# Rows of the edge gather fetched one at a time, a period of 16 groups ahead, by SyncE and ScalarE

**Profiler page.** The page is one execution under the profiler, slowest core; times in us unless marked ns, Lnnn a source line. Parts: engine busy times, 40 slices in busy tenths (PEclk is TensorE's granted clock), DMA queues, the critical chain, the costliest instruction groups (busy, mean ns, idle before and its releaser), DMA issues. The chain is left out here.

```text
span 8336.5 us, 116638 instructions
## 1 busy us (share of the span) xinstructions
PE 4902.4 (59%) x24909; PEld 3906.9 (47%) x24910; DVE 4741.3 (57%) x12098; ACT 1665.3 (20%) x7006; POOL 5128.3 (62%) x5417
## 2 busy tenths in 40 slices
PE   3433333333346666666666666666666666779994
PEld 2333333333334444444444444444444444749994
DVE  7822222222225777777777777777777777664445
ACT  3500000000002111111111241111111112653331
POOL 0077777777762777777777427777777774015552
PEclk9999999999995777777778777778777777569997
DMA  5411111111113555555555335555555553312226
GB/s 183 169 26 26 26 26 26 26 26 26 26 23 114 132 133 133 132 133 132 133 133 132 83 112 133 132 133 133 133 133 132 133 133 90 127 52 70 70 70 215
DMA packets 490309, 833.99 MB, mean 100 GB/s; under 512 B 121931, under 2 KB 334536, under 8 KB 483590
## 3 DMA queue, kind: packets, MB, share of 16 engines
q0 software_dynamic: 232576, 551.37, 25.3%
q1 hardware_dynamic: 244372, 269.09, 10.8%
q10 hardware_dynamic: 13298, 12.80, 0.4%
HBM read 750.73 MB, written 82.11 MB: 100 GB/s over the span
## 5 line engine op out<-in xcount | busy, mean ns | idle before, releaser
L708 POOL DMA_INDIRECT gat_rows<-gat_table,gat_idx x3328 | 3151.4, 947 | 1062.9 <-issue 892.5
L772 PE MATMUL gat_ps_sum<-gat_msg,gat_hot 128*128 128x260 f32 x6656 | 2378.8, 519 | 1099.5 <-DVE feat L791 1097.7
L772 PEld LDWEIGHTS gat_ps_sum<-gat_msg,gat_hot 128*128 128x128 f32 x6656 | 1630.6, 257 | 1469.5 <-DVE gat_msg L825 1120.8
L708 POOL DMA_INDIRECT gcn_rows<-gcn_table,gcn_idx x1664 | 1570.0, 944 | 857.8 <-issue 506.8
L772 PE MATMUL gcn_ps_sum<-gcn_rows,gcn_hot 128*128 128x64 f32 x3328 | 809.2, 425 | 1294.6 <-issue 945.3
L772 PEld LDWEIGHTS gcn_ps_sum<-gcn_rows,gcn_hot 128*128 128x128 f32 x3328 | 740.6, 327 | 1363.2 <-issue 1363.2
L791 DVE SCALAR_TENSOR_TENSOR feat<-gcn_ps_sum,in_first,feat 128x64 f32 x416 | 118.1, 284 | 1637.4 <-PE gcn_ps_sum L772 1637.4
L815 DVE TENSOR_TENSOR gat_logit<-gat_rows,gat_near 128x16 f32<-128x16 f32 x832 | 148.3, 178 | 1098.9 <-DMA gat_rows<-gat_table,gat_idx 1090.9
L757 PEld LDWEIGHTS gat_ps_near<-gat_tab,gat_hot_t 128*128 128x128 bf16 x6656 | 268.3, 101 | 886.4 <-issue 743.6
L757 PE MATMUL gat_ps_near<-gat_tab,gat_hot_t 128*128 128x24 bf16 x6656 | 311.8, 178 | 536.5 <-DVE gat_hot L803 533.9
L803 DVE TENSOR_TENSOR gat_hot<-gat_count,mod_t 128x512 f32<-128x512 f32 x832 | 566.2, 681 | 0.1
(11 more groups left out here) (302 smaller groups left out, 6476.9 us busy)
## 6 DMA issues: line engine op xcount, KB each, us to landing
gat_mod<-mod_rows SPq DMA_DIRECT2D x832, 128.0 KB
gi_mods<-mod_rows SPq DMA_DIRECT2D x52, 1024.0 KB, 4.6
gat_rows<-gat_table,gat_idx POOLq DMA_INDIRECT x3328
gcn_rows<-gcn_table,gcn_idx POOLq DMA_INDIRECT x1664, 2.4
gat_table<-feat SPq DMA_DIRECT2D x28, 910.0 KB, 4.2
mix_rows<-y_rows SPq DMA_DIRECT2D x98, 256.0 KB, 5.1
ffi_xr<-in_x_dram SPq DMA_DIRECT2D x24, 512.0 KB, 3.8
z_rows<-ffi_z SPq DMA_DIRECT2D x24, 512.0 KB, 4.8
```

The lines of the kernel that those rows point to most:

```text
L708: pool.indirect_dma_start(B["rows"][:, c, k, :], None, table, bass.IndirectOffsetOnAxis(ap=B["idx"][:, c, k:k + 1], axis=0)).then_inc(rows ...
L772: mm = pe.matmul(B["ps_sum"][b][:, 0:width], B["hot"][:, j, k, :], rhs, start=(k == 0), stop=(k == CH - 1))
```

**Old kernel.**

- median of 3 runs: 8336.83 us (8332.78 to 8337.14)
- the profiled execution: 8338.22 us, its span 8336.5 us, mean granted TensorE clock 0.841
- busy share of the span: POOL 62%, PE 59%, DVE 57%, PEld 47%, ACT 20%
- GCN edge stage (POOL's first to last gather): 397.0 to 2472.8 us
- first GAT edge stage: 2619 to about 4710 us
- second GAT edge stage: about 4914 to 6994 us
- L708, POOL's indirect DMAs: 1664 in the GCN stage, 3328 in the two GAT stages, 4721.4 us busy in all

**Computes.**

```python
x, src, dst                      # 12500 x 256, 212500, 212500
h = relu(gcn_conv(layernorm(x)))            # 64 wide
h = batch_norm(h)
h = gat_conv(h)                             # 4 heads of 64 = 256 wide
h = elu(batch_norm(h))
h = gat_conv(h); h = elu(batch_norm(h))     # 256 wide
x = x + h
x = x + ffn(layernorm(x))                   # 8 experts, the best 2 for each row

def gcn_conv(x, src, dst, W, b, n):
    h = x @ W
    return segment_sum(h[src] * norm[:, None], dst, n) + b

def gat_conv(x, src, dst, W, a_src, a_dst, b, n):
    h = (x @ W).reshape(n, 4, 64)
    e = leaky_relu(alpha_s[src] + alpha_d[dst], 0.2)
    w = exp(e - segment_max(e, dst, n)[dst])
    att = w / segment_sum(w, dst, n)[dst]
    return segment_sum(att[:, :, None] * h[src], dst, n) + b
```

**Patch.** A period of AHEAD = 16 groups is introduced. In each period, group 16n + 16 + 2 of every edge stage gets its last chunk (k = 3) from SP and not from POOL; in the GCN stage group 16n + 16 + 9 gets its last chunk from ACT in the same way. That helper works in three steps, with its own buffers `ahead_idx` (the 128 indices, on one partition) and `ahead` (the 128 rows), each twice:

- `bring`, 16 turns ahead: one DMA loads the chunk's 128 indices from `src` in DRAM.
- `fetch`, each turn: load BURST = 8 of the indices into registers (one TENSOR_LOAD), then issue 8 DMAs, each with its row's address from a register: one row of the table to one partition of `ahead`. In 16 turns all 128 rows are issued.
- `push`: wait for all 128 rows and for the slot, and then copy the chunk from `ahead` to `rows[:, slot, 3, :]` by one DMA inside the core's memory. Its semaphore is `pushed`.

POOL issues three indirect DMAs in such a group. Those who use the rows (PE's sum in the GCN stage, DVE's logits in the GAT stages) and ACT's copy of indices wait for `pushed` too in such groups. The counts of `rows_in` follow (`landed`). Since the pattern repeats after 16 groups, the loop body of POOL, PE, DVE (and ACT in the GAT stages) is now 16 groups, and that of SP, and of ACT in the GCN stage, 32 groups.

```diff
@@ -37,6 +37,9 @@
 CH = 4
 GE = CH * P
 RING = 4
+AHEAD = 16
+ATS = (2, 9)
+BURST = P // AHEAD
 PREP = 8
 SLOPE = 0.2
 EPS = 1e-5
...
              hot=T.sb("hot", [P, RING, CH, P]), ps_sum=[T.ps(f"ps_sum{i}") for i in range(2)])
+    helpers = 1 if gat else 2
+    B.update(ahead=T.sb("ahead", [P, helpers, 2, width]), ahead_idx=T.sb("ahead_idx", [1, helpers, 2, P], I32))
     if gat:
         B.update(mod=T.sb("mod", [P, RING, GE], BF16), hot_t=T.sb("hot_t", [P, RING, GE], BF16),
...
@@ -697,33 +702,103 @@
+    ahead_free = [M.sem(f"{L}ahead_free{h}") for h in range(len(ats))]
+    idx_in = [[M.sem(f"{L}ahead_idx_in{h}{b}") for b in range(2)] for h in range(len(ats))]
+    ahead_in = [[M.sem(f"{L}ahead_in{h}{b}") for b in range(2)] for h in range(len(ats))]
+
+    def landed(i, c):
+
+        turn, rest = CH * AHEAD // RING, CH * (c // RING + 1)
+        for at in ats:
+            if c % RING == at % RING and not (isinstance(i, int) and AHEAD * i + c < AHEAD + at):
+                turn, rest = turn - 1, rest - (c // AHEAD + (c % AHEAD >= at) - 1)
+        return 16 * turn * i + 16 * rest
+
+    def ahead(i, c):
+
+        if isinstance(i, int) and AHEAD * i + c < AHEAD:
+            return []
+        return [h for h, at in enumerate(ats) if c % AHEAD == at]
 
     def gather(pool):
         def group(i, c):
-            g = RING * i + c
+            j, g = c % RING, AHEAD * i + c
             pool.wait_ge(idx_staged, g + 1)
             wait(pool, rows_used, g - 3)
             pool.sem_inc(begun, 1)
-            for k in range(CH):
-                pool.indirect_dma_start(B["rows"][:, c, k, :], None, table,
-                                        bass.IndirectOffsetOnAxis(ap=B["idx"][:, c, k:k + 1], axis=0)
-                                        ).then_inc(rows_in[c], 16)
-        pace(pool, NG, [(group, 0)], RING)
-
-    def send_mods(sp):
-        def group(i, c):
-            g = RING * i + c
+            for k in range(CH - len(ahead(i, c))):
+                pool.indirect_dma_start(B["rows"][:, j, k, :], None, table,
+                                        bass.IndirectOffsetOnAxis(ap=B["idx"][:, j, k:k + 1], axis=0)
+                                        ).then_inc(rows_in[j], 16)
+        pace(pool, NG, [(group, 0)], AHEAD)
+
+    def helper(eng, h):
+
+        at, own = ats[h], ats[h] % RING
+        regs = [eng.alloc_register(f"{L}row{h}_{r}") for r in range(BURST)]
+        count = (NG - 1 - at) // AHEAD
+
+        def known(n):
+
+            return not isinstance(n, int) or n < count
+
+        def bring(i, c):
+
+            n, b = 2 * i + c // AHEAD, c // AHEAD % 2
+            if c % AHEAD == 0 and known(n):
+                first = (AHEAD * n + AHEAD + at) * GE + (CH - 1) * P
+                eng.dma_start(B["ahead_idx"][0:1, h, b, :], src[bass.ds(first, P)].rearrange("(a e) -> a e", a=1)
+                              ).then_inc(idx_in[h][b], 16)
+
+        def fetch(i, c):
+
+            n, b, part = 2 * i + c // AHEAD, c // AHEAD % 2, c % AHEAD
+            if not known(n):
+                return
+            if part == 0:
+                wait(eng, pushed[h], 16 * (n - 1))
+                eng.sem_inc(ahead_free[h], 1)
+                eng.wait_ge(idx_in[h][b], 16 * (i + c // AHEAD // 2 + 1))
+                eng.sem_inc(ahead_free[h], 1)
+            eng.load(regs, B["ahead_idx"][0:1, h, b, part * BURST:(part + 1) * BURST])
+            for r in range(BURST):
+                p = part * BURST + r
+                row = eng.snap(regs[r], min_val=0, max_val=S.N - 1)
+                eng.dma_start(B["ahead"][p:p + 1, h, b, :], table[bass.ds(row, 1), :]).then_inc(ahead_in[h][b], 16)
+
+        def push(i, c):
+
+            n, b = 2 * i + c // AHEAD, c // AHEAD % 2
+            if c % AHEAD == at - 1 and known(n):
+                eng.wait_ge(ahead_in[h][b], 16 * P * (i + c // AHEAD // 2 + 1))
+                eng.sem_inc(ahead_free[h], 1)
+                wait(eng, rows_used, AHEAD * n + (AHEAD + at - 3))
+                eng.dma_start(B["rows"][:, own, CH - 1, :], B["ahead"][:, h, b, :]).then_inc(pushed[h], 16)
+        return bring, fetch, push
+
+    def send(sp):
+        bring, fetch, push = helper(sp, 0)
+
+        def mods(i, c):
+            j, g = c % RING, 2 * AHEAD * i + c
             wait(sp, hot_built, g - 3)
-            sp.dma_start(B["mod"][:, c, :], mod_rows[one(g), :].to_broadcast([P, GE])).then_inc(mod_in[c], 16)
-        pace(sp, NG, [(group, 0)], RING)
+            sp.dma_start(B["mod"][:, j, :], mod_rows[one(g), :].to_broadcast([P, GE])
+                         ).then_inc(mod_in[j], 16)
+        pace(sp, NG, ([(mods, 0)] if gat else []) + [(bring, AHEAD), (fetch, 0), (push, -AHEAD)], 2 * AHEAD)
...
         def stage(i, c):
 
-            j, g = c % RING, RING * i + c
-            wait(act, rows_in[j], 64 * (i + c // RING))
+            j, g = c % RING, per * AHEAD * i + c
+            used = c - RING
+            wait(act, rows_in[j], landed(per * i, used))
+            for h in ahead(per * i, used):
+                wait(act, pushed[h], 16 * (per * i + used // AHEAD))
             act.copy(B["idx"][:, j, :], at1(K["src_t"], g)).then_inc(idx_staged, 1)
...
             act.activation(B["msg"][:, c % 2, :, FEAT:ROW], B["logit"][:, c % 2, :, :], ACT.Exp).then_inc(weighed, 1)
 
-        pace(act, NG, [(weigh, 2), (stage, RING + 2)] if gat else [(stage, RING)], RING)
+        if gat:
+            pace(act, NG, [(weigh, 2), (stage, RING + 2)], AHEAD)
+        else:
+            bring, fetch, push = helper(act, 1)
+            pace(act, NG, [(push, -AHEAD), (stage, RING), (bring, AHEAD), (fetch, 0)], 2 * AHEAD)
...
             if gat:
                 pe.wait_ge(msg_made, g + 1)
             else:
                 pe.wait_ge(hot_built, g + 1)
-                pe.wait_ge(rows_in[j], 64 * (i + c // RING + 1))
+                pe.wait_ge(rows_in[j], landed(i, c))
+                for h in ahead(i, c):
+                    pe.wait_ge(pushed[h], 16 * (i + c // AHEAD))
             wait(pe, added, g - 1)
             for k in range(CH):
...
```

More of the change, by code:

```diff
@@ L685, in weights, with fast_edges @@
     return B["weight"][b][:, 0:CH * HEADS].rearrange("p (c h) -> p c h", c=CH)
-def fast_edges(L, M, K, S, B, table, mod_rows, width, gat):
+def fast_edges(L, M, K, S, B, src, table, mod_rows, width, gat):
     NG = S.NG
@@ L699, in fast_edges @@
     rows_used = msg_made if gat else summed
+    ats = ATS[:1] if gat else ATS
+    pushed = [M.sem(f"{L}pushed{h}") for h in range(len(ats))]
+    ahead_free = [M.sem(f"{L}ahead_free{h}") for h in range(len(ats))]
[11 more added lines that the diff above has]
+        return [h for h, at in enumerate(ats) if c % AHEAD == at]
     def gather(pool):
         def group(i, c):
-            g = RING * i + c
+            j, g = c % RING, AHEAD * i + c
             pool.wait_ge(idx_staged, g + 1)
@@ L720, in act_program @@
     def act_program(act):
         regs = [act.alloc_register(f"{L}act_w{j}") for j in range(RING)]
+        per = 1 if gat else 2
         def stage(i, c):
-            j, g = c % RING, RING * i + c
-            wait(act, rows_in[j], 64 * (i + c // RING))
+            j, g = c % RING, per * AHEAD * i + c
[3 more added lines that the diff above has]
+                wait(act, pushed[h], 16 * (per * i + used // AHEAD))
@@ L739, in weigh @@
         def weigh(i, c):
-            g = RING * i + c
+            g = AHEAD * i + c
             act.wait_ge(logit_step, 4 * g + 4)
@@ L761, in total @@
         def total(i, c):
-            j, g, b = c % RING, RING * i + c, c % 2
+            j, g, b = c % RING, AHEAD * i + c, c % 2
             if gat:
@@ L774, in total @@
             mm.then_inc(summed, 1)
-        pace(pe, NG, [(total, 1), (look, 3)] if gat else [(total, 0)], RING)
+        pace(pe, NG, [(total, 1), (look, 3)] if gat else [(total, 0)], AHEAD)
     def dve_program(dve):
@@ L781, in add @@
         def add(i, c):
-            g, b = RING * i + c, c % 2
+            g, b = AHEAD * i + c, c % 2
             if c % RING == 0:
@@ L813, in logits @@
                                    AX, ALU.add))
-            dve.wait_ge(rows_in[j], 64 * (i + c // RING + 1))
+            dve.wait_ge(rows_in[j], landed(i, c))
+            for h in ahead(i, c):
+                dve.wait_ge(pushed[h], 16 * (i + c // AHEAD))
             link(dve.tensor_tensor(logit, B["rows"][:, j, :, FEAT:ROW], near[:, :, 0:HEADS], ALU.add))
@@ L827, in dve_program @@
         steps = [(messages, 1), (add, -1), (logits, 2), (hots, 3)] if gat else [(add, 0), (hots, 3)]
-        pace(dve, NG, steps, RING)
-    return dict(gather=gather, send_mods=send_mods, act=act_program, pe=pe_program, dve=dve_program)
+        pace(dve, NG, steps, AHEAD)
+    return dict(gather=gather, send=send, act=act_program, pe=pe_program, dve=dve_program)
 def general_buffers(T, gat):
@@ L970, in any_edges, with build_edges @@
     return dict(gather=gather, act=act_program, pe=pe_program, dve=dve_program)
```

(13 more changed lines are left out.)

6 lines of the change are left out of this document (3 added, 3 removed).

**Outcome.** The kernel now needs 1.4% less time.

| | before | after |
|---|---|---|
| median | 8334.81 us (8328.82 to 8337.14, 4 runs) | 8222.49 us (8216.85 to 8224.46, 4 runs) |
| the profiled execution, its span | 8338.22, 8336.5 us | 8222.94, 8221.1 us |
| GCN stage, POOL's first to last gather | 2075.9 us | 2014.4 us |
| first GAT stage | 2092.8 us | 2062.5 us |
| second GAT stage | 2092.5 us | 2072.8 us |

The changed kernel takes 0.9863 of the time before (95% interval 0.9848 to 0.9879); 8213 us had been predicted. The stages give 61.5 + 30.3 + 19.7 = 111.5 us; 3.9 us more lie between and behind them. The second GAT stage gives 10.6 us less than the first. (Before the change its gathers ran from 4915.7 to 7008.1 us; the end of 6994 us in the table of the kernel before is 14 us too early.)

What follows compares the result with a forecast made beforehand. POOL's making of descriptors was taken as the bound. From the profiled 8338.2 us, 125.0 us went (62.4 in GCN, 62.6 in the two GAT stages), other costs nothing, giving 8213 us; range 8,195 to 8,360.

Steps and rivals of the forecast that it cites:

- POOL is bound by the making of its gathers, 1.248 and 1.252 us each.: POOL in GCN and GAT stages: making descriptors, not moving bytes, sets 1.248 and 1.252 us per indirect DMA.
- POOL doesn't get faster: Rival: POOL's 1.25 us contains a wait for DMA engines, so more traffic eats the gain; 8,338 us, chance 0.04.
- 100 gathers are worth 125.0 us.: POOL: 50 indirect DMAs fewer in GCN save 62.4 us, 50 fewer in the two GAT stages 62.6 us.
- A row costs SP 0.459 us.: SP's fetch, per row: issue 0.333 us, register operation 0.046 us, two gaps of 0.04 us.
- The load of eight registers costs 0.35 us.: SP's and ACT's fetch: priced from ACT's load of four, 0.31 us, with its gap 0.35 us.
- SP keeps up, with 8% to spare in GAT.: SP's turn takes 4.55 us against POOL's 4.93 in GAT, and 4.02 us against 4.83 in GCN.
- the gain comes by half: Rival: one helper just fails, SP in GAT (8,271 us) or ACT in GCN (8,275 us); chance 0.12 shared with code loads.
- my signs of being wrong: Helpers issuing without pause, L769 over 0.38 us, VectorE waiting for `mod` or `pushed`, POOL waiting microseconds, instruction packets with SP pauses.
- The longer loops cost nothing.: Bodies of 16 or 32 groups cost nothing; SP fetching its loop head each round, 0.1 us a turn, fits its slack.
- The rival worked out from it: Code loads stop the stage 3 us in each of SP's some 10 rounds, three stages: 8,303 us; chance 0.12, shared.
- The new waits cost nothing.: SP's push and the `mod` behind it are covered, costing nothing; uncovered pushes would cost 180 us over three stages.
- ACT's turn in GCN, 4.63 us of 4.83.: ACT in GCN: eight rows 4.14 us, register load 0.35, index copy 0.14, together 4.63 us against POOL's 4.83.

**Why the prediction was right.**

- *POOL is bound by the making of its gathers, 1.248 and 1.252 us each.* Right: in every run a stretch of 1800 us holds 1442 or 1443 gathers in the GCN stage and, wherever POOL waits for nobody, 1438 to 1440 in a GAT stage, from 26 to 139 GB/s. The rival "POOL doesn't get faster" falls.
- *100 gathers are worth 125.0 us.* Right as a price: 61.5 + 30.3 us in the first two stages (of 62.4 + 31.3), and 124.0 us of 125.0 with `mod` in pairs. Of the 13.5 us that the changed kernel's stages lack, 11.6 are in the second GAT stage.
- *A row costs SP 0.459 us.* The form of the sum was right, two terms were off in opposite ways. The issue took 0.228 us where I took 0.333 from the `mod` (ACT: 0.217 against 0.382), even below the lower bound of 0.255. A MOVE of 0.029 us with its gap had not been counted, though `mod` showed it. A row is 0.418 us.
- *The load of eight registers costs 0.35 us.* Wrong: 0.72 us. I had taken the load of four as a price for one instruction; the load of eight takes more than twice as long on the same engine. The errors nearly cancel, which is luck: a turn of 4.70 us for the 4.55 predicted.
- *"SP keeps up, with 8% to spare in GAT."* This is the step that failed. With pauses, pushes and index loads the average is 159.2 / 32 = 4.98 us in one stage and 160.3 / 32 = 5.01 us in the other, against 157.7 / 32 = 4.93 us. I had put 0.1 us a turn for the loop's edge and 0.05 us for push and index load; it is 0.28 to 0.31 us together. In a round of the last stage this is 2.7 us for the jump, 1.5 us for the second pause, some 2 us for seven short pauses, and some 3.5 us for two pushes and two index loads. The rival "the gain comes by half" had put just this turn, 5.00 us, at 8,271 us. It did not come to that, because the loss falls only in the ten rounds of the loop and the leads of `mod` and of POOL's slots cover the first six; neither was part of my sum. That the time is 8,222 us and in the range is in this part luck. Three of my signs of being wrong are in the trace: VectorE waits for `mod` (243 times), POOL waits microseconds for `msg_made` (four times in the last stage), and instruction packets come with pauses of SP beside them.
- *The longer loops cost nothing.* Right for POOL, PE, DVE and ACT by themselves (ratio 0.9997), and SP's 2.7 us at each edge are what I had put down for a fetch. Wrong where SP has no slack left. The loops are also longer than the 600 instructions that I counted, since each row has a MOVE too: 923 on SP in the GAT stages, 824 on SP and 910 on ACT in the GCN stage. The Trainium skill, "Advanced Engine Details and Errata", section "ISA Cache", gives these engines two lines of 256 instructions; by it SP's loop is loaded anew in each round. That much the traces bear out, with 724 instruction packets of 8 KB where there were 38. A line of 256 instructions or 16 KB is not what they show: the packets are of 8 KB, and SP's short pauses are 128 instructions apart. The rival worked out from it, 3 us off the stage in every round, would have been 8,303 us; only the last stage's last rounds show it, four gaps of 3 us.
- *The new waits cost nothing.* Right, but for the four gaps: what POOL waits for ACT and DVE in the middle of the stages is otherwise 0.3 us, and no one is seen waiting for a push.
- *ACT's turn in GCN, 4.63 us of 4.83.* On the safe side: it takes 4.2 to 4.3 us where it does not wait, and has room for a ninth row.

**What to carry to other kernels.**

When work is taken off the engine that sets the pace and given to idle ones, count their average over a whole round of their loop, with branches, rare steps and code loads, and not the turn in the middle; a queue that runs ahead can hide a deficit: here one of 1% (1.5 us in 157.7) for all ten rounds but for one gap, and one of 1.6% for six, after which all of it shows. The pace of such a stage can be checked cheaply by lengthening the helper's turn by one instruction and by shortening it. And what is saved has a price that can be read before: the number of gathers times the pitch at which the engine makes them.

**What the hardware showed that was not expected.**

- A DMA of one row with its address in a register takes SP 0.228 us to issue and ACT 0.217 us; the first behind a register load takes 0.26 us on SP and 0.45 us on ACT (medians). To issue the copy of 128 rows inside the core takes SP 0.49 us.
- A load into registers takes ACT 0.31 us for four and 0.72 us for eight. It is not fixed: with ACT as a helper in the GAT stages its load of four had a median of 0.48 us (0.31 to 1.10).
- The jump back in a long loop stops SP (loops of 824 to 987 instructions) for 2.4 to 3.3 us, and VectorE (337 instructions) for 2.4 to 2.7 us on average. Loops of up to 183 instructions on ACT and 194 on POOL jump in 0.4 us or less. On SP, code written out in order has no such stop.
- SP pauses 0.35 us every 128 instructions, in long loops and in code written out. If such a point lies 6 or 8 instructions behind the loop's head, the pause there is 1.0 to 1.8 us; so a second long pause comes and goes when the loop is shifted by 64 instructions.
